# Adding the routed results inside the first layer's shared tiles, and a following stage that loads three tensors four batches deep

### What does this kernel compute?

```python
def _L0_ffn_ref(x, ...):                       # x: 16 x 512 x 128 tokens, normalised
    shared_out = gelu(x @ shared_up) @ shared_down       # 128 -> 512 -> 128
    routed_out = sum over the top two of eight experts e of gates[e] * expert_e(x)
    return shared_out + routed_out + x
...
xn = _layernorm(x)
s = _L0_attn_ref(xn, ...)
g = _silu(_L0_ffn_ref(xn, ...))
x = x + s * g
xn = _layernorm(x)
s = _L1_attn_ref(xn, ...)                      # needs v and the router's logits of this xn
...
```

### Which lines change?

In the first layer's shared tiles SyncE also loads the two routed halves of a tile, one tile behind the rows; before the first of them it waits for all scatters. GpSimd adds the halves and then the tile's normalised rows; VectorE's last addition takes that sum in place of the rows. In `head` the two routed tensors, GpSimd's addition and VectorE's addition are gone, and three loads per batch are issued four batches ahead.

```diff
@@ experts @@
+            first, second = (sb(f"c{l}_{n}", [P, N, HALVES, P]) for n in ("first", "second"))
+            tile_in = [S(f"tile_in{i}") for i in range(N)]
+            added, summed = S("added"), S("summed")
...
@@ SyncE @@
+                def load_routed(q, i):
+                    if isinstance(q, int) and q < 0:
+                        return
+                    if isinstance(q, int) and q == 0 and i == 0:
+                        for j in range(N):
+                            sp.wait_ge(routed_out[j], 32 * ROUTED_TURNS)
+                    k = N * q + i
+                    wait(sp, y_done, ROUTED + k - N + 1)
+                    for dst, src in ((first, first_view), (second, second_view)):
                         sp.dma_start(dst[:, i], src[bass.ds(k, 1)].rearrange("o p a n -> (o p) a n")
                                      ).then_inc(tile_in[i], 16)
...
                         if last:
                             load_tile(*follow(shared_turn(tt), i, -3))
+                        else:
+                            load_routed(*follow(shared_turn(tt), i, -1))
                         if not first_shared:
                             return
...
+                else:
+                    load_routed(SHARED // N - 1, N - 1)
@@ GpSimd @@
+                def add_up(q):
+                    for i in range(N):
+                        k = N * q + i
+                        carried(pool, (tile_in[i], 32), (tile_in[i], 32 * (q + 1)),
+                                (rows_in[i], 16 * (ROUTED_TURNS + q + 1)))
+                        pool.tensor_tensor(first[:, i], first[:, i], second[:, i], ALU.add).then_inc(added, 1)
+                        carried(pool, (added, 1), (added, k + 1))
+                        pool.tensor_tensor(first[:, i], first[:, i], rows[:, i, :, 0:P], ALU.add).then_inc(summed, 1)
+                if not last:
+                    loop(pool, SHARED // N, add_up)
@@ VectorE @@
-                        dve.tensor_tensor(y[:, i], made, rows[:, i, :, 0:P], ALU.add).then_inc(y_done, 1)
+                        dve.wait_ge(summed, N * shared_turn(tt) + i + 1)
+                        dve.tensor_tensor(y[:, i], made, first[:, i], ALU.add).then_inc(y_done, 1)
@@ head @@
-        old = [sb(f"h_{n}", [P, 2, TPB, P]) for n in ("x0", "s0", "first0", "second0", "shared0")]
+        AHEAD = 4
+        old = [sb(f"h_{n}", [P, AHEAD, TPB, P]) for n in ("x0", "s0", "ffn0")]
...
-        sources = (before.x_in, before.s, before.routed[0:TOKENS, :],
-                   before.routed[TOKENS:2 * TOKENS, :], before.shared)
+        sources = (before.x_in, before.s, before.shared)
...
-                load_old(0)
-                load_old(1)
+                for b in range(AHEAD):
+                    load_old(b)
                 for b in range(2):
                     store_x(b)
-                    load_old(b + 2)
                 for b in range(BATCH):
+                    if b + AHEAD < BATCH:
+                        load_old(b + AHEAD)
                     sp.wait_ge(normed, TPB * (b + 1))
...
-                    if b + 4 < BATCH:
-                        load_old(b + 4)
...
-                add_up(0)
-                add_up(1)
                 join(0)
...
-                    if b + 2 < BATCH:
-                        add_up(b + 2)
...
                 def gate(b):
-                    act.wait_ge(ffn_done, b + 1)
+                    act.wait_ge(x_in[b % AHEAD], 16 * len(old) * (b // AHEAD + 1))
```

More of the change, by code:

```diff
@@ L684, in experts @@
             pads_out = [L.queue_semaphore(f"pads_out{i}") for i in range(2)]
+            first, second = (sb(f"c{l}_{n}", [P, N, HALVES, P]) for n in ("first", "second"))
+            tile_in = [S(f"tile_in{i}") for i in range(N)]
+            added, summed = S("added"), S("summed")
+            first_view, second_view = (L.routed[c * TOKENS:(c + 1) * TOKENS, :].rearrange(
+                "(t a p) n -> t p a n", a=HALVES, p=P) for c in range(2))
         WEIGHT_DMAS = 2 if l == 0 else 3
@@ L746, in load_tile @@
                                      ).then_inc(tile_in[i], 16)
+                def load_routed(q, i):
[7 more added lines that the diff above has]
+                    for dst, src in ((first, first_view), (second, second_view)):
+                        sp.dma_start(dst[:, i], src[bass.ds(k, 1)].rearrange("o p a n -> (o p) a n")
+                                     ).then_inc(tile_in[i], 16)
                 def step(tt, i, shared):
@@ L1469, in head @@
         xn = sb("h_xn", [P, 2, TPB, P])
-        old = [sb(f"h_{n}", [P, 2, TPB, P]) for n in ("x0", "s0", "first0", "second0", "shared0")]
-        x_old, s_old, first, second, ffn = old
+        AHEAD = 4
+        old = [sb(f"h_{n}", [P, AHEAD, TPB, P]) for n in ("x0", "s0", "ffn0")]
+        x_old, s_old, ffn = old
         silu = sb("h_silu", [P, 2, TPB, P])
@@ L1477, in head @@
         ps_v = [psum(f"h_ps_v{s}")[:, :].rearrange("p (t n) -> p t n", n=P) for s in range(2)]
-        x_in = [S(f"x_in{s}") for s in range(2)]
+        x_in = [S(f"x_in{s}") for s in range(AHEAD)]
         xn_out = [S(f"xn_out{s}") for s in range(2)]
@@ L1482, in head @@
         x_out = [S(f"x_out{s}") for s in range(2)]
-        added, ffn_done, gated, product, joined = (
-            S("added"), S("ffn"), S("gated"), S("product"), S("joined"))
+        gated, product, joined = S("gated"), S("product"), S("joined")
         var_done, sd_done, normed, stat, rstd_done = (
@@ L1500, in load_old @@
                 def load_old(b):
-                    wait(sp, joined, b - 1)
+                    wait(sp, joined, b - AHEAD + 1)
                     for dst, src in zip(old, sources):
-                        sp.dma_start(dst[:, b % 2], rows(src, b)).then_inc(x_in[b % 2], 16)
+                        sp.dma_start(dst[:, b % AHEAD], rows(src, b)).then_inc(x_in[b % AHEAD], 16)
                 def store_x(b):
@@ L1528, in _ @@
                 dve.memset(v[:, :, :, :, HD:VC], 1.0)
-                def add_up(b):
-                    dve.wait_ge(added, b + 1)
-                    dve.tensor_tensor(ffn[:, b % 2], first[:, b % 2], ffn[:, b % 2], ALU.add).then_inc(ffn_done, 1)
                 def join(b):
@@ L1536, in join @@
                     dve.wait_ge(gated, b + 1)
-                    dve.tensor_tensor(silu[:, s], s_old[:, s], silu[:, s], ALU.mult).then_inc(product, 1)
+                    dve.tensor_tensor(silu[:, s], s_old[:, b % AHEAD], silu[:, s], ALU.mult).then_inc(product, 1)
                     wait(dve, x_out[s], 16 * (b // 2))
@@ L1540, in join @@
                     dve.wait_ge(product, b + 1)
-                    dve.tensor_tensor(x[:, s], silu[:, s], x_old[:, s], ALU.add).then_inc(joined, 1)
+                    dve.tensor_tensor(x[:, s], silu[:, s], x_old[:, b % AHEAD], ALU.add).then_inc(joined, 1)
                 def measure(b):
@@ L1589, in _ @@
                     leave_v(b)
[L1591 to L1596, removed]
             @block.scalar
@@ L1600, in gate @@
                 def gate(b):
-                    act.wait_ge(ffn_done, b + 1)
+                    act.wait_ge(x_in[b % AHEAD], 16 * len(old) * (b // AHEAD + 1))
                     wait(act, joined, b - 1)
-                    act.activation(silu[:, b % 2], ffn[:, b % 2], ACT.Silu).then_inc(gated, 1)
+                    act.activation(silu[:, b % 2], ffn[:, b % AHEAD], ACT.Silu).then_inc(gated, 1)
                 def sqrt(b):
```

### What does the profiler show before the change?

The page is one execution under the profiler, slowest core; times in us unless marked ns, Lnnn a source line. Parts: engine busy times, 40 slices in busy tenths (PEclk is TensorE's granted clock), DMA queues, the critical chain, the costliest instruction groups (busy, mean ns, idle before and its releaser), DMA issues. The chain is left out here.

```text
span 2857.0 us, 62392 instructions
## 1 busy us (share of the span) xinstructions
PE 2601.2 (91%) x15822; PEld 1813.8 (63%) x15822; DVE 1891.9 (66%) x4690; ACT 1441.0 (50%) x2301; POOL 1235.4 (43%) x1821
## 2 busy tenths in 40 slices
PE   6679999999999869999855499999999998999998
PEld 4435555555555459999844266666666654899998
DVE  5688888888888613322166588888888885333344
ACT  2436666666666612222243166666666665444343
POOL 0021222212222235551011478888888886455433
PEclk9869999999999979999955699999999999999999
DMA  5763333333333276663296488888888884877765
GB/s 171 224 184 72 69 66 72 65 70 71 65 74 63 56 267 212 211 210 113 71 279 191 95 192 193 198 195 193 198 189 199 190 196 108 232 229 230 215 189 158
DMA packets 462916, 448.25 MB, mean 157 GB/s; under 512 B 84081, under 2 KB 323185, under 8 KB 461553
## 3 DMA queue, kind: packets, MB, share of 16 engines
q1 hardware_dynamic: 408624, 356.57, 50.9%
q0 software_dynamic: 21296, 55.68, 5.5%
q10 hardware_dynamic: 32912, 35.01, 4.8%
HBM read 212.64 MB, written 106.50 MB: 112 GB/s over the span
## 5 line engine op out<-in xcount | busy, mean ns | idle before, releaser
L1337 DVE TENSOR_REDUCE d_maxima<-d_ps_m 128x1 f32<-128x512 f32 x1024 | 672.2, 688 | 78.1 <-PE d_ps_m L1410 68.1
L1315 ACT ACTIVATE normed<-d_ps_s 128x1024 f32<-128x1024 f32 x512 | 496.6, 1020 | 289.1 <-PE d_ps_s L1391 288.9
L1964 ACT ACTIVATE d_probs<-d_ps_s 128x512 f32<-128x512 f32 (+1 forms) x704 | 356.3, 561 | 162.0 <-PE d_ps_s L2171 157.2
L1410 PE MATMUL d_ps_m<-d_k,d_q 96*128 96x512 f32 x1024 | 398.5, 433 | 16.7 <-DVE d_ps_o L1325 16.3
L827 PEld LDWEIGHTS c_ps_y<-c_down,c_hT 128*128 128x128 f32 x3328 | 402.6, 192 | 9.3
L827 PE MATMUL c_ps_y<-c_down,c_hT 128*128 128x128 f32 x3328 | 405.7, 275 | 0.0
L863 POOL DMA_INDIRECT routed<-c_y,c_tags x288 | 277.3, 963 | 288.1 <-DVE c_y L1000 215.1
L815 PE MATMUL c_ps_h<-c_xT,c_up 128*128 128x256 f32 x1664 | 400.0, 384 | 0.0
L1410 PEld LDWEIGHTS d_ps_m<-d_k,d_q 96*128 96x128 f32 x1024 | 196.3, 192 | 273.3 <-DVE d_maxima L1337 221.2
L2062 DVE CUSTOM_DVE_ANT_0 d_masked<-d_ps_m,mask 128x384 f32<-128x384 f32 (+1 forms) x512 | 298.6, 621 | 104.1 <-PE d_ps_m L2196 101.9
L1391 PE MATMUL d_ps_s<-d_q,d_k 98*128 98x512 f32 x1024 | 333.8, 408 | 0.0
(11 more groups left out here) (282 smaller groups left out, 3586.9 us busy)
## 6 DMA issues: line engine op xcount, KB each, us to landing
d_qk<-d_parts SPq DMA_DIRECT2D x768, 128.0 KB
c_down<-in_down SPq DMA_DIRECT2D x152, 256.0 KB
d_x<-d_x_parts ACTq DMA_DIRECT2D x192, 128.0 KB, 3.3
c_up<-in_up SPq DMA_DIRECT2D x76, 258.0 KB
c_up<-in_up SPq DMA_DIRECT2D x76, 256.0 KB
c_rows<-slots_in SPq DMA_DIRECT2D x144, 132.0 KB, 2.6
d_q<-q SPq DMA_DIRECT2D x128, 128.0 KB
slots_in<-pads POOLq DMA_DIRECT2D x18, 528.0 KB, 4.3
```

What stands on the lines that cost most here:

```text
L1315: act.activation(probs[:, offset % PROBS, 2 * pair:2 * pair + 2, 0:wide], pair_scores(kb, pair), ACT.Exp, scale=L.scale).then_inc(exps, 1)
L1337: dve.tensor_reduce(maxima[:, h, qb:qb + 1], ps_m[r][:, :], AX.X, ALU.max).then_inc(drained, 1)
L1410: mm = pe.matmul(bank[:, 0:wide], q[g][0:M_ROW, h, qb * P:(qb + 1) * P], k[g][0:M_ROW, h, 0:wide], start=True, stop=True)
L1964: act.activation(probs[kb][:, i * heads:(i + 1) * heads, :], ps_s[r][:, 0:heads * wide].rearrange("p (h n) -> p h n", h=heads), ACT.Exp, s ...
```

### How fast was the old version?

| | |
|---|---|
| median of three runs (lowest to highest) | 2858.73 us (2856.88 to 2865.66) |
| the profiled execution: its own time, span | 2859.03 us, 2857.0 us |
| PE busy, DVE, ACT, POOL over the span | 91%, 66%, 50%, 43% |
| mean granted TensorE clock | 0.942 |
| 1400 to 1420 us (shared tiles): PE busy, granted clock, transfer rate | 20.00 of 20 us, 1.00, 53 GB/s |
| 1420 to 1440 us (barrier, start of `head`): PE busy, granted clock, rate | 0.53 of 20 us, 0.63, 145 GB/s |
| 1480 to 1500 us (`head`): PE, DVE, ACT, POOL busy of 20 us | 14.67, 15.10, 12.24, 3.80 |
| 1480 to 1500 us: granted clock, DMA share, rate | 0.50, 1.13, 322 GB/s |
| first load of `head` issued; last store of `v` issued | 1425.28 us; 1550.14 us |

### What did the forecast say?

It took TensorE to bound the shared tiles and transfers (322 GB/s) to bound `head`. A gain of about 24 us less a loss of about 12 us made it about 12 us faster: 2846 us, range 2836 to 2854 us.

### Faster or slower?

The kernel now needs 2.9% more time.

The changed kernel takes 2947.86 us (median of 4 runs, 2942.65 to 2949.39) against 2859.36 us (4 runs, 2856.88 to 2865.66): a ratio of 1.0291, 95% interval 1.0275 to 1.0307. The spans of the profiled pair are 2940.9 us and 2857.0 us, 83.9 us apart.

The account below looks back on a forecast made before the run.

Parts of the forecast that it names:

- The strongest way to be slower that it named: Batch stays near 6.4 us, second stage gains only 11 us, stall with slower clock takes 14 us: 2862 us; slower 0.05.
- The stall at the first shared tiles: First layer's shared tiles: third tile's rows land about 1313 us, turned at 1303.09 us before; TensorE stalls about 10 us.
- the restart at a lower clock: After the shared-tile stall: clock falls in idle time, so 2 us added for restarting at half clock; about 12 us together.
- The two loads per tile and GpSimd's two additions: Shared tiles: TensorE busy without a gap, transfers at 53 GB/s, GpSimd idle, so the added work fits beside it.
- The gain in `head`: Stage behind the shared tiles: about 15 us over 13 batches plus an earlier start, together about 24 us.
- The chain over TensorE at half clock: In `head`: with loads cut to about 5.0 us a batch, this chain takes over as limit at about 5.5 us.
- The first gating product: Start of `head`: with three loads and no addition, the first product comes some 7 us earlier than 1439.40 us.
- The net of 12 us: Whole kernel: 24 us gained in `head` less 12 us lost in the shared tiles, about 12 us faster; faster 0.77.

### Why was the prediction wrong?

The prediction was 2846 us, 12 us faster, with 2836 to 2854 us as its range; the kernel became 88.5 us slower.

**The main cause.** The change altered the number of VectorE's instructions ahead of the second layer's attention. Its loop over batches, the same 267 instructions in both kernels, moved by 11 places in VectorE's stream, and there instructions are fetched in every turn: the 500 us from 1800 us on have 43 instruction packets, and none in the kernel before. After each of the loop's 12 jumps back VectorE comes about 4.1 us late (49.2 us in 12 waits that the profile puts down to no engine and no transfer), and it stops again a few instructions later, 1.87 us in one of the turns. TensorE waits for it (2.96 and 1.15 us in one turn), the mean granted clock in that stage falls from 1.00 (2.4 GHz throughout) to 0.93 (some of it at 1.2 GHz), and the stage takes 851.6 us in place of 756.7 us: 94.9 us over 12 turns, or 7.9 us a turn. The two stops are about 6 us of that; the rest was not taken apart. With the loop moved back to its old place by cutting one memset of VectorE's into twelve, 11 instructions that add no work, the changed kernel took 2857.22 us against 2861.77 us of the kernel before; with the loop of the kernel before moved to the new place, by giving 11 of VectorE's semaphore clears to SyncE and with nothing of the change in it, that kernel took 2951.60 us. The first run takes the loss away and the second makes it without the change, so it is shown that the loop's place in VectorE's stream is the cause. That refetching is how the place acts rests on the packets that bring instructions: 106 on their queue in each of the three slow kernels, 46 or 47 in each of the three fast ones, and some of them arrive during the stops.

The place decides, and not the distance from the old one: with the loop's first instruction at place 1608 or 1612 of VectorE's stream the changed kernel took 2947.86 and 2943.09 us, at 1602 or 1619 it took 2856.72 and 2857.22 us. At both slow places the second stop of a turn stands ahead of place 1617, and behind places 1613 and 1614, so if it marks a border between fetched pieces, a piece starts at 1615 to 1617.

**What the prediction did with it.** Its sum held two stages, the first layer's shared tiles and `head`, the stage behind them, and put the effect on the rest of the program, whose code is unchanged, at nothing and without a reason. That step failed: the second layer's attention became 94.9 us longer. The strongest way to be slower that it named, 2862 us, stayed inside the same two stages.

**The stall at the first shared tiles, about 10 us with 2 us for the restart at a lower clock: right.** SyncE now waits for the last scatter of the routed tiles before it issues further loads. TensorE waited 9.98 us for the rows behind that wait, and the next eight matmuls took 3.62 us in place of 1.89 us. From the first copy of the expert stage to the first load behind it the kernel before takes 425.2 us (1000.1 to 1425.3) and the changed one 439.3 us (996.1 to 1435.4); with the loop put back it is 435.7 us (999.6 to 1435.3). The loss of 10.5 to 14.1 us encloses the 12 us. The two loads per tile and GpSimd's two additions fit beside TensorE, as forecast: from 1316 to 1416 us TensorE is busy for 99.50 of 100 us.

**The gain in `head`, about 24 us from three loads in place of five and two additions fewer: nearly right.** From its first load to the start of the next stage it takes 127.6 us before and 105.5 us after, 22.1 us less. Between batches 1 and 14 a batch takes 5.66 us and no longer 6.66 us, where 5.5 us was forecast. The chain over TensorE at half clock (1.2 GHz) sets it, as forecast: the granted clock is 0.50 from 1500 to 1520 us, with TensorE busy for 17.54 of the 20 us. From 1460 to 1530 us no engine waits for a transfer any more, where GpSimd had waited 60.1 us for loads. The first gating product came 6.0 us after the first load, where it was 14.1 us, a gain of 8.2 us in place of 7 us.

**The net of 12 us: 8.0 us over the two stages in the changed kernel, and less at the end of the program.** The second attention begins 12.0 us earlier, the very figure of the forecast, but 4.0 us of that was there when the expert stage began, ahead of the change; that the two figures meet is luck. Over the two stages the gain is 22.1 less 14.1 us, or 8.0 us. With the loop put back it is 13.5 us over the two stages, and yet the whole kernel gains only 4.5 us, so without the shift too the forecast is more than twice the gain. In that run the attention is then 759.3 us against 756.7 us, and the last expert stage is 3.3 us longer than before (418.7 against 415.4 us from the first copy to the last matmul). With the loop moved six places the other way the two stages take 761.8 and 417.9 us. Runs of the kernel with the loop put back lie between 2851.72 and 2862.42 us, and why the two later stages are a little longer is left open.

### What carries over to other kernels?

A change to one stage shifts the code of every later loop on the engines whose instruction count it alters, and such a shift can cost more than the change brings: here an untouched loop of 267 instructions made the kernel about 90 us slower at one place, and not at places six before it and eleven behind it. When time appears in a stage that was not touched, look for waits ended by "issue" at the head of a loop, count them against its jumps back, and compare the packets on the instruction queues of the two pages. Then move that engine's stream by a few instructions before judging the change: here the judgement turned from 2.9% slower to 0.2% faster.

### What was not expected of the hardware?

Queue 14, which brings instructions, has 59 packets more (106 against 47), only 0.5 MB in all, and the kernel takes 88.5 us longer: the queue's share of the DMA engines stays at 0.1%, so the cost is the wait and not the traffic. A late start of 4.1 us goes with a turn that is about 94.9 / 12 = 7.9 us longer, as a second stop, TensorE's idle time and a lower clock come with it: over the 20.6 us from 1907.86 us on, which hold one late start, the granted clock is 0.75. The place decides it: 106 packets at both slow places, and 46 in the changed kernel with its loop back at the old place or six places further from it.
